# One of four delta blocks spread by matmul, du's buffer refilled in halves: a two-layer scan and convolution kernel

## The chip, the cores and the metric

The kernel runs on one core of one Trainium2 chip. The metric is device time in microseconds; three runs of the kernel before took 9750.04, 9746.74 and 9733.07 us, median 9746.74. All data are float32.

## The reference

Layer 0 is a selective scan over 8 tokens per pixel, forward and backward, on 4 images of 256 x 64 x 64; layer 1 is two snake-convolution blocks on its output. What the change touches is layer 0:

```python
xz = xf @ W_in                       # (pixels, 8 tokens, 32) -> 64 + 64
xp, z = (xz[..., :DIN], xz[..., DIN:])
xs = jnp.concatenate([xp, xp[:, ::-1]], axis=0)      # both directions
delta = jax.nn.softplus(dts + b_dt)                  # step size, per channel
def step(hst, inp):
    d_t, u_t, B_t, C_t = inp
    dA = jnp.exp(d_t[:, :, None] * A)                # 64 channels x 16 states
    hst = dA * hst + (d_t * u_t)[:, :, None] * B_t[:, None, :]
    y_t = jnp.einsum('bdn,bn->bd', hst, C_t)
    return (hst, y_t)
```

Then the gated output is projected back, normalized in groups and added to x. Layer 1 computes per block a convolution, two deformable convolutions along a row and along a column, and their fusion.

## The kernel before

The four images run one after the other; each has a scan (16 tiles of 256 pixels) and then layer 1. The steps below all lie in the scan. A tile is worked in 8 **groups**, each for 8 of the 64 channels with 16 states: 128 partitions by four **blocks** (one token and its mirror each) of 512 columns. Delta and du (delta times u) exist once per channel, on 32 partitions per block; a group needs each of its 8 channels repeated on 16 partitions. This repetition goes through DRAM: `keep` (L317) writes a tile's delta and du to `scr`, eight transfers of 128 KB; `spread` (L323) reads a group's rows back, repeated. Per group there are three such reads: block 0 of delta (256 KB), blocks 1 to 3 of delta (768 KB), all of du (1024 KB). `delta_s` and `du_s` are single buffers.

What the engines do in a group:

- SP issues the transfers in a written order (L355): for each step block 0 of the next group's delta once all exponentials of this group are done, du two groups ahead once the four products of the next group are done, and delta's other blocks once three exponentials of the next group are done.
- GpSimd multiplies du by the repeated B (`products`, L437, four times, into `g`) and later the states by C (`weigh_c`, L429).
- ScalarE computes the exponentials (`exps`, L860) in the order of blocks 3, 2, 1, 0, from `delta_s` into the PSUM banks `dec`. In its written order it does the exponentials of the next group's blocks 3, 2, 1 within a group, between evictions of `p_misc`, the one PSUM bank of all small matmuls.
- VectorE runs the scan itself, 16 dependent steps and one more per group, L1209 first and L1270 last. L1209 waits for the group's products and for the exponentials of blocks 3, 2 and 1; L1270 alone needs block 0.
- TensorE sums the weighted states (`gather_y`, L516; for groups 0 and 4 after the matmuls `skip` and `eye`) and does the next tile's projections through `p_misc`: two `w_in_x` in group 0, the tile's outputs `w_out`, `w_flip` in group 1, the step sizes `w_dts`, `w_dt` in group 2, `w_bc` in 3, `w_in_z` in 4, `sum_states` in 5, the four repeats copy_b in group 6 and copy_c in group 7. `misc_use` (L526) has five slots per group; slots 0 and 1 stand ahead of `gather_y`, 2 to 4 behind it.

All waits are semaphores written by hand; `chain` counts VectorE's 16 steps, `USED` names the step after which a block of `dec` is free (block 0: step 16, the last).

Of the kernel before, what the change touches and what calls it, by code (L numbers as in the profile page):

```python
# [5 lines left out]
def two_layer_program(nc, w, out):  # L6
# [18 lines left out]
    ARENA = 32256  # L25
    BLKS = QUADS
    RB = 8
# [4 lines left out]
    with ctx:  # L32
# [20 lines left out]
        gather = sb("gather", [P, GPH, 32])  # L53
        copy_b = sb("copy_b", [P, P])
# [59 lines left out]
        delta_s = carve(BLKS, WIDE)  # L114
# [50 lines left out]
        delta0_in = sem("delta0_in")  # L165
        du_in = sem("du_in")
# [70 lines left out]
        EXP_ORDER = (3, 2, 1, 0)  # L237
        D8 = 8
        PAIRS = TILES // 2
# [52 lines left out]
        def grid(a):  # L292
# [4 lines left out]
                   (w_bc, "W_BC"), (w_out, "W_out"), (w_flip, "W_flip"), (ds, "Ds"), (bdt2, "b_dt"), (w_cb, "W_CB"), (half32, "half32"), (eye, "ident"), (gather, "gather"),  # L297
# [9 lines left out]
        def _(sp):  # L307
# [15 lines left out]
            def spread(n, dst, buf, gi, first, end, landed):  # L323

                rows = scr[n, buf, gi // GPH, D8 * (gi % GPH):D8 * (gi % GPH) + D8, first:end, :]
                sp.dma_start(dst[:, first:end, :].rearrange("p q c -> p (q c)"),
                             rows.rearrange("d q c -> d (q c)").unsqueeze(0).broadcast_to(
                                 (P // D8, D8, (end - first) * WIDE))).then_inc(landed, 16)

            def spread_delta(buf, gi):  # L330
                spread(0, delta_s, buf, gi, 1, BLKS, delta_in)

            def spread_delta0(buf, gi):
                spread(0, delta_s, buf, gi, 0, 1, delta0_in)

            def spread_du(buf, gi):
                spread(1, du_s, buf, gi, 0, BLKS, du_in)

            def lead(T):

                sp.wait_ge(delta_ok, T.at(1, 1))
                keep(0, delta, 0)
                keep(1, du, 0)

            def first_spreads(T):
                sp.wait_ge(scr_in, T.at(128, 128))
                spread_delta(0, 0)
                spread_delta0(0, 0)
                spread_du(0, 0)
                sp.wait_ge(g_done, T.at(BLKS * GROUPS, BLKS))  # L350
                spread_du(0, 1)
                sp.wait_ge(exp_done, T.at(BLKS * GROUPS, 3))
                spread_delta(0, 1)

            def tile_steps(T, t, image):  # L355
                nb = 1 - T.buf
                for gi in range(GROUPS):
                    if gi == 0 and not (isinstance(t, int) and t >= TILES - 2):
                        sp.wait_ge(misc_full, T.at(PER, (2 * PER if T.first else PER + 8) + LEAD))
                        load(image, t + 2, T.buf)  # L360
                    if gi < 7 or not T.last:

                        sp.wait_ge(exp_done, T.at(BLKS * GROUPS, BLKS * gi + BLKS))
                        if gi == 6 and not T.last:
                            keep(1, du, nb, range(QUADS - 1, QUADS))
                            sp.wait_ge(scr_in, T.at(128, 256))
                        spread_delta0(*((T.buf, gi + 1) if gi < 7 else (nb, 0)))
# [7 lines left out]
                    if gi == 5 and not T.last:  # L375
                        sp.wait_ge(delta_ok, T.at(1, 2))
                        keep(0, delta, nb)
                        keep(1, du, nb, range(QUADS - 1))
# [38 lines left out]
        def _(pool):  # L417
# [40 lines left out]
        def _(pe):  # L458
# [46 lines left out]

            def outputs(T):
# [49 lines left out]
            def tile_steps(T, t):  # L556
                b, nb = T.buf, 1 - T.buf
                for gi in range(GROUPS):
# [7 lines left out]
                    for slot in (2, 3, 4):  # L566
                        misc_use(T, gi, slot)

# [12 lines left out]
            def lead(T):  # L581
# [3 lines left out]
                c_and_b(T, 0)  # L585
                sum_states(T)
# [191 lines left out]
            def one_image(image, nxt):  # L778
                lead(Tile(image * TILES, 0, 0))
# [17 lines left out]
        def _(act):  # L797
# [55 lines left out]
            def exps(T, gi, more, q, lead=False):  # L853

                if q == 3 or q == 0:
                    act.wait_ge(delta_in if q else delta0_in, T.at(16 * GROUPS, 16 * more + 16))
                if not lead:

                    act.wait_ge(chain, T.at(CPER * GROUPS, CPER * (more - 1) + USED[q]))
                fn(dec[:, q, :], delta_s[:, q, :], ACT.Exp, scale=a_neg[:, gi:gi + 1]).then_inc(exp_done, 1)  # L860
# [743 lines left out]
```

## Time and profile before

| | us |
|---|---|
| runs, median (lowest to highest) | 9746.74 (9733.07 to 9750.04) |
| the profiled execution | 9757.37 |
| its span | 9755.5 |
| VectorE busy | 7600.9 (78%) |
| TensorE busy | 6368.0 (65%) |
| GpSimd busy | 5300.1 (54%) |
| ScalarE busy | 3206.4 (33%) |

The profiled execution is 10.6 us longer than the median of the runs. Shares of the whole span mix two kinds of stages: four scans of about 1700 us, and layer 1 of about 700 us after each. A wait in one of them is read in that stage. "Idle before" is the time an engine stood still just ahead of an instruction, with what ended it; the granted clock is the share of TensorE's 2.4 GHz, and 0.50 is its lower level, 1.2 GHz.

### The profile page before, as it was taken

How to read it: one execution, taken by the hardware profiler on the slowest of the kernel's cores; microseconds unless marked ns; L12 is line 12 of the kernel's file. 1: busy time of each engine (PE TensorE's matmuls, PEld its weight loads, DVE VectorE, ACT ScalarE, POOL GpSimd, SP SyncE). 2: the span in 40 equal slices, each digit the busy share in tenths (PEclk: the TensorE clock that was granted, in tenths of full speed). 3: DMA queues.
4: the chain of work that ended last, by engine and by line, in shares of the span. 5: the costliest groups of instructions: out<-in, count | busy, mean ns of one | idle time of the engine just before them, and what ended most of it. 6: DMA issues, size and time to landing. Idle time of an engine off the chain costs nothing. (4 is left out here: it accounts for less than half of the span.)

```text
span 9755.5 us, 76094 instructions
## 1 busy us (share of the span) xinstructions
PE 6368.0 (65%) x13744; PEld 2048.7 (21%) x13744; DVE 7600.9 (78%) x11580; ACT 3206.4 (33%) x4647; POOL 5300.1 (54%) x4102
## 2 busy tenths in 40 slices
PE   5555555699655555469955555557995555554799
PEld 1111111244111111124411111112441111111344
DVE  6999999842699999984279999998417999999841
ACT  3333333212433433321233343332123333333122
POOL 5777777200577777710057777771006777777100
PEclk6666666899666666689966666658996566566899
DMA  5777777200577777720067777771006777777100
GB/s 144 170 169 172 167 170 166 69 8 15 136 170 172 170 170 172 167 61 8 15 145 170 171 169 170 173 168 52 8 15 151 170 171 171 171 170 168 45 8 17
DMA packets 295030, 1213.83 MB, mean 124 GB/s; under 512 B 35873, under 2 KB 54697, under 8 KB 227113
## 3 DMA queue, kind: packets, MB, share of 16 engines
q1 hardware_dynamic: 294696, 1210.68, 52.1%
q14 instruction: 282, 2.30, 0.1%
q8 instruction: 52, 0.85, 0.0%
HBM read 1126.65 MB, written 83.89 MB: 124 GB/s over the span
## 5 line engine op out<-in xcount | busy, mean ns | idle before, releaser
L437 POOL TENSOR_TENSOR arena<-arena 128x512 f32<-128x512 f32 x2048 | 2707.2, 1354 | 3288.5 <-DMA arena<-scr 2417.3
L429 POOL TENSOR_TENSOR arena<-arena 128x512 f32<-128x512 f32 x2048 | 2611.7, 1297 | 477.2 <-DVE arena L1267 181.1
L860 ACT ACTIVATE p_six<-arena,a_neg 128x512 f32<-128x512 f32 x2048 | 1363.0, 686 | 2516.6 <-DMA arena<-scr 1322.4
L522 PE MATMUL p_y<-arena,gather 128*32 128x512 f32 x4096 | 863.2, 931 | 1336.0 <-POOL arena L429 1336.0
L519 PE MATMUL p_y<-arena,skip 128*128 128x512 f32 x256 | 265.5, 1140 | 906.2 <-POOL arena L429 906.2
L1209 DVE TENSOR_TENSOR p_six<-p_six,arena 128x512 f32<-128x512 f32 x512 | 356.4, 696 | 450.9 <-ACT p_six L860 351.6
L504 PE MATMUL p_misc<-arena,copy_c 32*128 32x512 f32 x512 | 529.8, 1136 | 232.1 <-ACT arena L845 232.1
L504 PE MATMUL p_misc<-arena,copy_b 32*128 32x512 f32 x512 | 486.4, 1047 | 263.8 <-DVE arena L1179 135.0
L845 ACT ACTIVATE arena<-p_misc 128x512 f32<-128x512 f32 x512 | 304.5, 595 | 1054.7 <-PE p_misc L504 690.3
L1432 DVE TENSOR_TENSOR arena<-arena,img 128x512 f32<-128x512 f32 x64 | 44.1, 693 | 735.8 <-ACT arena L1020 735.8
L522 PEld LDWEIGHTS p_y<-arena,gather 128*32 128x32 f32 x4096 | 98.4, 134 | 2027.4 <-POOL arena L429 1839.6
L698 PE MATMUL p_six<-arena,wx 128*128 (+1 forms) x1152 | 500.9, 592 | 3.4 <-ACT arena L994 2.6
L660 PE MATMUL p_six<-img,wx 128*128 (+1 forms) x1152 | 500.1, 592 | 0.0
L1389 DVE COPY arena<-arena x32 | 13.8, 430 | 489.6 <-ACT arena L989 489.6
L469 PE MATMUL p_misc<-xt,w_in_x 128*128 128x512 f32 x256 | 251.9, 1086 | 200.2 <-ACT arena L806 178.1
L1217 DVE TENSOR_TENSOR p_six<-p_six,arena 128x512 f32<-128x512 f32 x512 | 357.8, 699 | 15.6
L1235 DVE TENSOR_TENSOR p_six<-p_six,arena 128x512 f32<-128x512 f32 x512 | 357.1, 697 | 15.4
L1227 DVE TENSOR_TENSOR p_six<-p_six,arena 128x512 f32<-128x512 f32 x512 | 356.1, 695 | 13.3
L1221 DVE TENSOR_TENSOR arena<-p_six,arena 128x512 f32<-128x512 f32 x512 | 353.2, 690 | 15.5
L1266 DVE TENSOR_TENSOR arena<-p_six,arena 128x512 f32<-128x512 f32 x512 | 353.2, 690 | 15.4
L1231 DVE TENSOR_TENSOR arena<-p_six,arena 128x512 f32<-128x512 f32 x512 | 353.0, 690 | 15.5
L1240 DVE TENSOR_TENSOR arena<-p_six,arena 128x512 f32<-128x512 f32 x512 | 353.0, 689 | 15.5
(161 smaller groups left out, 12032.2 us busy)
## 6 DMA issues: line engine op xcount, KB each, us to landing
arena<-scr SPq DMA_DIRECT2D x512, 1024.0 KB, 7.1
arena<-scr SPq DMA_DIRECT2D x512, 768.0 KB, 9.5
arena<-scr SPq DMA_DIRECT2D x512, 256.0 KB, 4.4
scr<-arena SPq DMA_DIRECT2D x512, 128.0 KB, 6.3
xt<-in_x_pair SPq DMA_DIRECT2D x64, 256.0 KB, 9.5
arena<-in_x SPq DMA_DIRECT2D x4, 4096.0 KB, 12.5
out<-arena SPq DMA_DIRECT2D x32, 512.0 KB, 2.8
wx<-in_block SPq DMA_DIRECT2D x8, 1920.0 KB, 10.7
```

The costliest lines, as they stand in the source:

```text
L429: nc.gpsimd.tensor_tensor(S[:, gi % 2, q, :], S[:, gi % 2, q, :], crep[:, buf, q, :], ALU.mult).then_inc(w_ready, 1)
L437: nc.gpsimd.tensor_tensor(g[:, gi % 2, q, :], du_s[:, q, :], brep[:, q, :], ALU.mult).then_inc(g_done, 1)
L504: mm(p_misc[:], wt[QS[q], :], bc[QS[q], :], start=True, stop=True).then_inc(misc_full, 1)
L522: i = mm(p_y[QS[q], :], gather[:, gi % GPH, :], S[:, gi % 2, q, :], start=False, stop=gi % GPH == GPH - 1)
L660: i = mm(p_dec[:, k, :], c1_conv[:, c, tap, :], img[:, c, rows(rb, tap // 3), tap % 3:tap % 3 + W], start=c == 0 and tap == 0, stop=c == C ...
L698: i = mm(p_dec[:, m, :], c2_conv[:, tap, P * m:P * m + P], hz[:, rows(rb, tap // 3), tap % 3:tap % 3 + W], start=tap == 0, stop=tap == 8)
L860: fn(dec[:, q, :], delta_s[:, q, :], ACT.Exp, scale=a_neg[:, gi:gi + 1]).then_inc(exp_done, 1)
L1209: m = k.step(tt(f[1], a[1], x[0], ALU.mult))
L1217: m = k.step(tt(f[2], a[2], s[1], ALU.mult))
L1221: m = k.step(tt(s[2], f[2], x[2], ALU.add))
L1227: m = k.step(tt(f[3], a[3], s[2], ALU.mult))
L1235: m = k.step(tt(pair(f[4]), pair(a[3]), pair(s[3])[:, ::-1, :], ALU.mult))
```

## The change

Block 0 of delta no longer goes through DRAM. A new weight `w_spread` (zeros and ones) repeats the group's 8 channels of block 0 from `delta` itself with one matmul into bank 0 of `dec`, and the exponential of block 0 reads and writes that bank. The remaining delta transfers are blocks 2 and 3 together (512 KB) and block 1 (256 KB); `delta_s` has three blocks. du is read in two halves of 512 KB, each asked for when two products are done, with a semaphore each. At a tile's turn all seven writes to `scr` are issued in step 5, ahead of group 7's delta, and block 1 of group 7 waits until all have landed.

```diff
+    BY_DMA = 3
...
             def spread_delta(buf, gi):
-                spread(0, delta_s, buf, gi, 1, BLKS, delta_in)
...
+                spread(0, delta_s[:, 1:BY_DMA, :], buf, gi, 2, BY_DMA + 1, delta_in)
+
+            def spread_delta1(buf, gi):
+                spread(0, delta_s[:, 0:1, :], buf, gi, 1, 2, delta1_in)
+
+            def spread_du(buf, gi, half):
+                spread(1, du_s[:, 2 * half:2 * half + 2, :], buf, gi, 2 * half, 2 * half + 2, du_in[half])
+
+            def keep_both(buf):
+                keep(0, delta, buf, range(1, BY_DMA + 1))
+                keep(1, du, buf)
...
-                        sp.wait_ge(g_done, T.at(BLKS * GROUPS, BLKS * gi + 2 * BLKS))
-                        spread_du(*to)
-                        sp.wait_ge(exp_done, T.at(BLKS * GROUPS, BLKS * gi + BLKS + 3))
+                        turn = gi == 5 and not T.last
+
+                        for half in range(2):
+                            sp.wait_ge(g_done, T.at(BLKS * GROUPS, BLKS * gi + BLKS + 2 * half + 2))
+                            spread_du(*to, half)
+                        if turn:
+                            sp.wait_ge(delta_ok, T.at(1, 2))
+                            keep_both(nb)
+                        sp.wait_ge(exp_done, T.at(BLKS * GROUPS, BLKS * gi + BLKS + (3 if turn else 2)))
                         spread_delta(*to)
...
+                        if turn:
+                            sp.wait_ge(scr_in, T.at(KEPT, 2 * KEPT))
+                        else:
+                            sp.wait_ge(exp_done, T.at(BLKS * GROUPS, BLKS * gi + BLKS + 3))
+                        spread_delta1(*to)
...
             def products(T, gi, more, b_free):
-                pool.wait_ge(du_in, T.at(16 * GROUPS, 16 * more + 16))
                 for q in range(BLKS):
+                    if q % 2 == 0:
+                        pool.wait_ge(du_in[q // 2], T.at(16 * GROUPS, 16 * more + 16))
...
+            def spread_delta(T, buf, gi, more, q, lead=False):
+
+                if not lead:
+                    pe.wait_ge(chain, T.at(CPER * GROUPS, CPER * (more - 1) + USED[q]))
+                mm(dec[:, q, :], w_spread[QS[q], gi % GPH, :], delta[QS[q], buf, gi // GPH, :],
+                   start=True, stop=True).then_inc(delta_mm, 1)
...
                     for slot in (2, 3, 4):
                         misc_use(T, gi, slot)
+                    if gi == 7 and not T.last:
+                        pe.wait_ge(delta_ok, T.at(1, 2))
+                    if gi < 7 or not T.last:
+                        spread_delta(T, b if gi < 7 else nb, (gi + 1) % GROUPS, gi + 1, 0)
...
+                if q in BY_PE:
+                    act.wait_ge(delta_mm, T.at(len(BY_PE) * GROUPS, len(BY_PE) * more + BY_PE.index(q) + 1))
...
+                src = dec[:, q, :] if q in BY_PE else delta_s[:, q - 1, :]
+                fn(dec[:, q, :], src, ACT.Exp, scale=a_neg[:, gi:gi + 1]).then_inc(exp_done, 1)
```

The new matmul stands at the end of TensorE's step of each group, behind slot 4. At the seam of groups 5 and 6 TensorE's row was, in the kernel before (`half` is sum_states):

```order
L500 MATMUL p_misc<-arena,half 128x512 [waits misc_free]
L464 REGISTER_ALU
L504 MATMUL p_misc<-arena,copy_b 128x512 [waits misc_free]
L516 REGISTER_ALU
L522 MATMUL p_y<-arena,gather 32x512 [waits w_ready]
L522 MATMUL p_y<-arena,gather 32x512 x3
L464 REGISTER_ALU
L504 MATMUL p_misc<-arena,copy_b 128x512 [waits misc_free]
```

In the changed kernel the same place reads (line numbers there are 14 to 21 higher):

```order
L514 MATMUL p_misc<-arena,half 128x512 [waits misc_free]
L523 REGISTER_ALU
L524 MATMUL p_six<-arena,w_spread 128x512 [waits chain]
L478 REGISTER_ALU
L518 MATMUL p_misc<-arena,copy_b 128x512 [waits misc_free]
L537 REGISTER_ALU
L543 MATMUL p_y<-arena,gather 32x512 [waits w_ready]
L543 MATMUL p_y<-arena,gather 32x512 x3
L478 REGISTER_ALU
L518 MATMUL p_misc<-arena,copy_b 128x512 [waits misc_free]
```

The first copy_b, which could run as soon as `p_misc` was free, now stands behind a matmul that waits for the last step of group 5. At the seam of groups 1 and 2 it is the step sizes (`w_dts`) that stood directly behind the outputs, in the kernel before:

```order
L511 MATMUL p_misc<-arena,w_flip 128x256 x2
L464 REGISTER_ALU
L479 MATMUL p_misc<-arena,w_dts 8x512 [waits misc_free]
L479 MATMUL p_misc<-arena,w_dts 8x512
L516 REGISTER_ALU
L522 MATMUL p_y<-arena,gather 32x512 [waits w_ready]
```

and in the changed one:

```order
L532 MATMUL p_misc<-arena,w_flip 128x256 x2
L523 REGISTER_ALU
L524 MATMUL p_six<-arena,w_spread 128x512 [waits chain]
L478 REGISTER_ALU
L493 MATMUL p_misc<-arena,w_dts 8x512 [waits misc_free]
L493 MATMUL p_misc<-arena,w_dts 8x512
L537 REGISTER_ALU
L543 MATMUL p_y<-arena,gather 32x512 [waits w_ready]
```

Here the step sizes and the gather behind them now follow the last step of group 1.

## Rows read from the trace of the kernel before

**Rows 1.** The page's costliest groups: line, engine, shapes, count | busy us, mean ns | idle before, releaser.

```profile
L437 POOL TENSOR_TENSOR arena<-arena 128x512 f32<-128x512 f32 x2048 | 2707.2, 1354 | 3288.5 <-DMA arena<-scr 2417.3
...
L860 ACT ACTIVATE p_six<-arena,a_neg 128x512 f32<-128x512 f32 x2048 | 1363.0, 686 | 2516.6 <-DMA arena<-scr 1322.4
...
L1209 DVE TENSOR_TENSOR p_six<-p_six,arena 128x512 f32<-128x512 f32 x512 | 356.4, 696 | 450.9 <-ACT p_six L860 351.6
```

**Rows 2.** Busy us of each engine in image 1's scan, granted clock, DMA share, GB/s.

```profile
2506.20:4207.00 1700.80, 918.64 (x1905) 225.94 (x1904) 1579.95 (x2357) 635.65 (x921) 1319.27 (x1020) 0.62 0.72 170
```

**Rows 3.** VectorE's timeline in one tile: start us, us, instruction, idle before it.

```profile
944.56 0.70 DVE L1209 TENSOR_TENSOR p_six<-p_six,arena 128x512 f32<-128x512 f32 x1 [0.57 <-ACT p_six L860]
...
956.83 0.70 DVE L1209 TENSOR_TENSOR p_six<-p_six,arena 128x512 f32<-128x512 f32 x1 [0.94 <-ACT p_six L860]
...
969.66 0.70 DVE L1209 TENSOR_TENSOR p_six<-p_six,arena 128x512 f32<-128x512 f32 x1 [0.98 <-ACT p_six L860]
...
1001.61 0.69 DVE L1209 TENSOR_TENSOR p_six<-p_six,arena 128x512 f32<-128x512 f32 x1
...
1014.30 0.69 DVE L1209 TENSOR_TENSOR p_six<-p_six,arena 128x512 f32<-128x512 f32 x1
...
1025.69 0.70 DVE L1209 TENSOR_TENSOR p_six<-p_six,arena 128x512 f32<-128x512 f32 x1
...
1039.36 0.70 DVE L1209 TENSOR_TENSOR p_six<-p_six,arena 128x512 f32<-128x512 f32 x1 [2.35 <-ACT p_six L860]
```

**Rows 4.** The page's DMA issues: count, KB each, median us to landing.

```profile
arena<-scr SPq DMA_DIRECT2D x512, 1024.0 KB, 7.1
arena<-scr SPq DMA_DIRECT2D x512, 768.0 KB, 9.5
```

**Rows 5.** GpSimd's timeline, the products made in group 1 of that tile.

```profile
950.65 4.97 POOL L437 TENSOR_TENSOR arena<-arena 128x512 f32<-128x512 f32 x4 [2.36 <-DMA arena<-scr]
```

**Rows 6.** TensorE's timeline in groups 1 and 2 of that tile.

```profile
948.35 2.07 PE L519 MATMUL p_y<-arena,skip 128*128 128x512 f32 x2 [2.98 <-POOL arena L429]
...
955.58 1.88 PE L479 MATMUL p_misc<-arena,w_dts 128*8 128x512 f32 x4 [0.81 <-ACT img L850]
```

**Rows 7.** TensorE's timeline in groups 5 and 7 of that tile.

```profile
1004.29 2.08 PE L519 MATMUL p_y<-arena,skip 128*128 128x512 f32 x2 [11.54 <-POOL arena L429]
...
1009.69 1.12 PE L500 MATMUL p_misc<-arena,half 128*128 128x512 f32 x2
...
1027.18 2.07 PE L504 MATMUL p_misc<-arena,copy_c 32*128 32x512 f32 x2 [0.69 <-ACT arena L845]
1029.18 1.94 PE L522 MATMUL p_y<-arena,gather 128*32 128x512 f32 x8
1031.05 2.07 PE L504 MATMUL p_misc<-arena,copy_c 32*128 32x512 f32 x2
```

**Rows 8.** ScalarE's timeline: evictions of outputs, step size, copy_b(1), copy_b(2), copy_c(2).

```profile
954.92 0.60 ACT L850 ACTIVATE img<-p_misc 128x512 f32 x1
...
963.66 0.69 ACT L819 ACTIVATE arena<-p_misc,bdt 128x512 f32<-128x512 f32 x1 [5.57 <-PE p_misc L484]
...
1021.02 0.60 ACT L845 ACTIVATE arena<-p_misc 128x512 f32<-128x512 f32 x1 [2.16 <-PE p_misc L504]
...
1023.78 0.60 ACT L845 ACTIVATE arena<-p_misc 128x512 f32<-128x512 f32 x1 [0.97 <-PE p_misc L504]
...
1037.47 0.58 ACT L845 ACTIVATE arena<-p_misc 128x512 f32<-128x512 f32 x1
```

**Rows 9.** Stretches of that tile; the granted clock is the third number from the end.

```profile
951.80:961.50 9.70, 5.75 (x29) 2.00 (x28) 8.58 (x16) 3.07 (x5) 8.74 (x8) 1.00 0.72 164
...
1008.00:1014.30 6.30, 4.47 (x13) 0.82 (x12) 6.27 (x11) 1.72 (x3) 4.09 (x4) 0.77 0.64 151
1014.30:1025.69 11.39, 7.57 (x15) 1.69 (x14) 11.05 (x19) 4.18 (x7) 10.11 (x9) 0.50 0.63 170
1025.69:1039.36 13.67, 10.07 (x17) 2.18 (x16) 11.05 (x17) 4.77 (x8) 7.48 (x7) 0.50 0.72 173
```

More of the change, by code:

```diff
@@ L237, in two_layer_program @@
         EXP_ORDER = (3, 2, 1, 0)
+        BY_PE = (0,)
         D8 = 8
+        KEPT = 16 * (BLKS + BY_DMA)
         PAIRS = TILES // 2
@@ L325, in spread @@
                 rows = scr[n, buf, gi // GPH, D8 * (gi % GPH):D8 * (gi % GPH) + D8, first:end, :]
-                sp.dma_start(dst[:, first:end, :].rearrange("p q c -> p (q c)"),
+                sp.dma_start(dst.rearrange("p q c -> p (q c)"),
                              rows.rearrange("d q c -> d (q c)").unsqueeze(0).broadcast_to(
@@ L330, in spread_delta @@
             def spread_delta(buf, gi):
-                spread(0, delta_s, buf, gi, 1, BLKS, delta_in)
[L333 to L337, printed above, removed]
+                spread(0, delta_s[:, 1:BY_DMA, :], buf, gi, 2, BY_DMA + 1, delta_in)
[6 more added lines that the diff above has]
+                keep(1, du, buf)
             def lead(T):
                 sp.wait_ge(delta_ok, T.at(1, 1))
-                keep(0, delta, 0)
-                keep(1, du, 0)
+                keep_both(0)
             def first_spreads(T):
-                sp.wait_ge(scr_in, T.at(128, 128))
+                sp.wait_ge(scr_in, T.at(KEPT, KEPT))
                 spread_delta(0, 0)
[L348 to L351, printed above, removed]
+                spread_delta1(0, 0)
+                for half in range(2):
+                    spread_du(0, 0, half)
+                for half in range(2):
+                    sp.wait_ge(g_done, T.at(BLKS * GROUPS, 2 * half + 2))
+                    spread_du(0, 1, half)
+                sp.wait_ge(exp_done, T.at(BLKS * GROUPS, 2))
+                spread_delta(0, 1)
                 sp.wait_ge(exp_done, T.at(BLKS * GROUPS, 3))
-                spread_delta(0, 1)
+                spread_delta1(0, 1)
             def tile_steps(T, t, image):
@@ L360, in tile_steps @@
                         load(image, t + 2, T.buf)
[L361 to L367, printed above, removed]
                     if gi < 6 or not T.last:
                         to = (T.buf, gi + 2) if gi < 6 else (nb, gi - 6)
-                        sp.wait_ge(g_done, T.at(BLKS * GROUPS, BLKS * gi + 2 * BLKS))
-                        spread_du(*to)
-                        sp.wait_ge(exp_done, T.at(BLKS * GROUPS, BLKS * gi + BLKS + 3))
-                        spread_delta(*to)
[L375 to L378, printed above, removed]
+                        turn = gi == 5 and not T.last
+                        for half in range(2):
+                            sp.wait_ge(g_done, T.at(BLKS * GROUPS, BLKS * gi + BLKS + 2 * half + 2))
[4 more added lines that the diff above has]
+                        sp.wait_ge(exp_done, T.at(BLKS * GROUPS, BLKS * gi + BLKS + (3 if turn else 2)))
+                        spread_delta(*to)
+                        if turn:
[3 more added lines that the diff above has]
+                        spread_delta1(*to)
             def one_image(image, nxt):
@@ L579, in begin, with lead @@
                     step_sizes_out(T, n - 3)
-            def lead(T):
+            def lead(T, image):
                 T.misc = 5
@@ L585, in lead @@
                 c_and_b(T, 0)
+                pe.wait_ge(h2_ok, image * (2 * BLOCKS) + 2)
+                pe.wait_ge(delta_ok, T.at(1, 1))
+                for q in (0,):
+                    spread_delta(T, 0, 0, 0, q, lead=True)
                 sum_states(T)
@@ L778, in one_image @@
             def one_image(image, nxt):
-                lead(Tile(image * TILES, 0, 0))
+                lead(Tile(image * TILES, 0, 0), image)
                 walk(pe, image, tile_steps)
@@ L1560 @@
     d["gather"] = gather
+    spread = np.zeros((128, 4, 128), np.float32)
+    for n in range(4):
+        spread[:, n, :] = rows[:, None] % 32 == 8 * n + rows[None, :] % 8
+    d["spread"] = spread
     d["ident"] = np.eye(128, dtype=np.float32)
```

21 lines of the change are left out of this document (11 added, 10 removed).

## The prediction

> **What bounds the kernel now.** I read the stages first. In the scan of one image VectorE is busy 1579.95 of 1700.80 us while the DMA engines show 0.72 and TensorE's granted clock averages 0.62 [rows 2]: VectorE is the limit, with a few per cent of gaps. The groups of instructions say where the gaps lie: almost all of VectorE's idle time stands before L1209, the first step of each group, 450.9 us in the whole run, and 351.6 us of it was ended by ScalarE's exponentials (L860) [rows 1]. That sum over 64 tiles, 5.5 us a tile, is all that the change can win in the scan, some 3.6%. Those exponentials themselves wait, and so does GpSimd's product L437, mostly for `arena<-scr` transfers [rows 1].
>
> Next I took one tile apart, the one whose group 1 starts at 944.56. Its waits before L1209 are 0.57 us (group 1), 0.94 (group 2), 0.98 (group 3), under 0.1 (group 7) and 2.35 (group 0 of the next tile) [rows 3]. Its loop over the transfers is plain: GpSimd waits 2.36 us for du, then works 4.97 us [rows 5]; only then is du's 1 MB asked for again, and it needs 7.1 us, with delta's 768 KB landing behind it after 9.5 us [rows 4]. 7.1 + 4.97 = 12.1 us, where VectorE alone needs 11.3 (12.27 less its 0.94 in group 1).
>
> **The change part by part.** *Transfers.* Per group 2 MB become 1.75 MB, and du's first half is asked for after two products instead of four, some 2.5 us earlier. Per half the loop is about 2.5 us of products and at most the 7.1 us of the old full transfer: 9.6 us, below 11.3. Delta's two blocks are asked for after the exponential of block 2, block 1 after its own, so both have most of a group. I take the DMA waits as gone: up to 4.9 us in this tile. If halves land no sooner than wholes, nothing is won (rival D). At the turn of a tile, SP issues seven writes to `scr` ahead of group 7's delta and waits for their landing before block 1. Behind that wait stand the next tile's du halves. It costs nothing as long as group 7's exponentials wait longer for TensorE, as below; cover gone, it is bounded by 0 and the 7.1 us of one transfer for the last of them.
>
> *Exponential in place.* The same 2048 activations of 686 ns [rows 1], one in four now read from PSUM; ScalarE is far from full, so 0. Block 0's result is needed only by the last step of its group, so the extra matmul ahead of it hides by itself.
>
> *The matmul.* This is where it costs. 128 per image have the shape of the copies (32 rows, 128x512), for which a row shows 2.07 us at clock 0.50, and 2.00 us until the next can start [rows 7, 9]. It stands at the end of TensorE's step and waits for L1270, the last step of the group, which directly precedes the next L1209 where nothing waits; I start the matmul 0.14 us after that L1209. So what used to run ahead of the group's end is now queued behind it, and ScalarE waits for that in its own order. Two stretches of the tile feel it.
>
> *Groups 6 to 0.* Before, copy_b(0) was done ahead of group 6. Now from S6 = 1014.30: the matmul starts at 1014.44, copy_b(0) at 1016.44, the gather at 1018.44, copy_b(1) at 1020.31 (1.87 after a gather, 1029.18 to 1031.05 [rows 7]), and its eviction 2.1 later, at 1022.45 instead of 1021.02. The next eviction is 2.76 later (1021.02 to 1023.78 [rows 8]), 1025.21, and L1209 of group 7 follows 1.91 behind that (1023.78 to 1025.69 [rows 3, 8]): 1027.12, so 1.4 late. In group 7 a further matmul sits between copy_b(3) and copy_c(0): copy_b(3) at 1025.86 (the eviction's 0.60 [rows 8] behind 1025.21), matmul 1027.86, copy_c(0) 1029.86, gather 1031.86, copy_c(1) 1033.73, evicted at 1035.84, copy_c(2) evicted at 1038.60 against 1037.47, L1209 1.89 later: 1040.49 against 1039.36. So instead of winning 2.35 us the stretch loses 1.1. Bounds: 0, if the clock is still up when it begins (it falls inside 1008.0 to 1014.3, mean 0.77 [rows 9]), to +1.2. I take +0.8, nearer to the upper end, since groups 6 and 7 run at 0.50 from end to end [rows 9].
>
> The Trainium skill ("TensorE: Matmul & The Clock Gate", "Why this matters for your kernels") would have it otherwise: sustained matmul work without gaps brings the full clock, and the added matmuls close gaps. By that the stretch would lose its wait (rival C). Here copy_c, gather and copy_c follow each other without a gap from 1027.18 to 1033.1, and 1025.69 to 1039.36 is granted 0.50 [rows 7, 9], so I do not count on it.
>
> *Groups 1 to 3.* GpSimd no longer runs late, so skip starts 2.68 after L1209 as in group 5 (1001.61 to 1004.29 [rows 3, 7]) and not 3.79 (944.56 to 948.35 [rows 3, 6]). From skip to the eviction of the outputs took 6.57 (948.35 to 954.92), to L1209 of group 2 another 1.91 [rows 3, 6, 8]: S2 = S1 + 11.2, and up to 12.1 when the clock rises later; I take 11.8. Group 2's step sizes (w_dts) ran at 955.58, ahead of S2. Now the matmul waits until S1 + 11.4 and w_dts follows at 12.4: 1.88 us with the clock up [rows 6], about 3.8 with it down. Gather (from S2 + 2.6) and one w_dt matmul (2.0) then put the first step-size eviction at S1 + 18.4, clock up for w_dts, and S3 lies 6.00 behind that (963.66 to 969.66 [rows 3, 8]): S1 + 24.4, and 27.0 if matmul and w_dts both run at half clock; 23.2 is the floor, with no waits. Before: 25.10. The clock was up from 951.8 to 961.5 [rows 9], 6.6 us past the start of the outputs' eviction [rows 8], but in group 5 it fell within 3.5 us of the last matmul (1009.69 + 1.12 [rows 7] to 1014.3). I take 24.7, near the former: -0.4, from -1.9 to +1.9.
>
> *Group 0 to 1* has no such queue: -0.6, its whole wait. Groups 3 to 5 had none and keep 0: there the matmul delays evictions that have over a group's slack.
>
> *Sum.* Per tile -0.6 - 0.4 + 0.8 = -0.2 us; over the 56 tiles with both stretches -11. Each image's last tile projects nothing for a next one and wins about 2 of its waits (0.57 + 0.94 + 0.98): -8. Each image's start reads 256 KB less before the first exponential, which I put at -1.5 (0 to -2.4, the difference of the 9.5 and 7.1 rows): -6. There the matmul waits for `h2_ok` and `delta_ok` ahead of sum_states, but the copies behind it wait for the exponentials anyway: 0. The spread table is one more load at the start, under 1 us. Together -25: 9757.4, the profiled execution (span 9755.5), gives about 9732. That execution lies 10.6 above the median 9746.7, so against the median: 9722, and I say **9720 us**, -0.3%. What one measurement of this kernel can tell from no change is about 0.2%, 20 us.
>
> **The rivals.** *A, slower: half clock in both stretches.* The clock falls before group 2's step sizes, S3 comes at S1 + 27.0, and S6 to 0 costs 1.1: -0.6 + 1.9 + 1.1 = +2.4 per tile, 56 times = +134, less the 14 of the ends: 9867. It decides where w_dts ends later than about S1 + 15; then S3 falls behind the old 25.1. For it: the fall in group 5 [rows 9]. Against: those 6.6 us of full clock past the outputs.
> *B: groups 1 to 3 lose all waits*, because the clock stays up over gather and w_dt too: -0.6 - 1.9 + 0.8 = -1.7, 56 times -95, ends -14: about 9638.
> *C: the clock is up in groups 6 and 7 as well*, since the added matmul fills the gaps between the copies: -0.6 - 0.4 - 2.4 = -3.4, 56 times -190, ends -14: about 9543. The 0.50 of rows 9 speaks against. It is the time to which the page of the Trainium skill named above would lead.
> *D: the change does not relieve the transfers*, halves landing as late as wholes: waits of groups 1 to 3 stay, 0.8 is added at the turn: +45, about 9790.
>
> **How the numbers follow.** The forecast, within 45 us either way, 0.45; A and what lies towards it 0.27; B 0.15; C 0.07; D 0.06. Of the forecast's 0.45 about 0.24 lies below -20 us, 0.18 within 20 us, 0.03 above. Faster: 0.24 + 0.15 + 0.07 = 0.46, and 0.01 for a weak D; same 0.18 + 0.03 from the near side of A = 0.21; slower 0.32. The range goes from just under B (9600) to A (9865), leaving out C and what lies beyond A. The forecast's own range is 9675 to 9765.
>
> **What would show it.** L437's wait for DMA nearly gone, and L860's for `arena<-scr` with it; L1209's wait still some 300 us in all, ended by ScalarE, but in groups 2, 3, 7 and 0. TensorE's rows: the new matmul at the end of each group, 2.07 us where the clock is 0.50. Group 6 to group 0 of the next tile near 25.8 us (25.06 before), group 1 to 3 near 24.7, group 0 to 1 at 11.8. It is wrong if group 6 to 0 comes below 24 us (the copies do not queue, or the clock rises), if w_dts runs at 3.8 us (A), or if exponentials still wait for `scr` (D).

## The result, and the profile after

The changed kernel takes 9577.01 us (median of four runs, 9574.95 to 9580.26) against 9748.39 for the kernel before on the same chip: ratio 0.9824, 95% interval 0.9807 to 0.9841, some 171 us less. The forecast was 9720; the direction was right, the size was not, and the time lies below the range's lower end. The profiled execution has a span of 9578.5 us (9755.5 before), so 177 us are to be found.

The page of the kernel after, the groups that answer to [rows 1]; L524 is the new matmul, the second L892 the new in-place exponential, and VectorE's first step is now L1241 (the last step is L1302):

```profile
L451 POOL TENSOR_TENSOR arena<-arena 128x512 f32<-128x512 f32 x2048 | 2741.9, 1370 | 2224.7 <-DMA arena<-scr 2211.4
...
L524 PE MATMUL p_six<-arena,w_spread 32*128 32x512 f32 x1024 | 968.4, 1043 | 1717.3 <-DVE p_six L1302 1714.0
L892 ACT ACTIVATE p_six<-arena,a_neg 128x512 f32<-128x512 f32 x1536 | 1032.2, 689 | 1472.8 <-DVE p_six L1267 688.8
...
L1241 DVE TENSOR_TENSOR p_six<-p_six,arena 128x512 f32<-128x512 f32 x512 | 355.6, 695 | 279.9 <-ACT p_six L892 155.5
...
L892 ACT ACTIVATE p_six<-p_six,a_neg 128x512 f32<-128x512 f32 x512 | 337.1, 658 | 452.5 <-PE p_six L524 451.8
```

The exponentials now wait 65.1 us for `arena<-scr` instead of 1322.4, and VectorE's idle time before its first step fell from 450.9 to 279.9 us: 171 of the 177 us. GpSimd's wait for DMA fell only from 2417.3 to 2211.4 us, but most of that lies between the images. Read in image 1's scan alone, the groups of instructions of the kernel before say (idle before, and what ended it):

```profile
L437 POOL TENSOR_TENSOR arena<-arena 128x512 f32<-128x512 f32 x508 | 670.6, 1353 | 268.5 <-DMA arena<-scr 247.6 <-ACT arena L845 20.9
...
L860 ACT ACTIVATE p_six<-arena,a_neg 128x512 f32<-128x512 f32 x508 | 338.0, 686 | 611.5 <-DMA arena<-scr 331.0 <-DVE p_six L1258 108.1 <-DVE p_six L1235 75.3
```

and those of the kernel after, in the same scan (2461.0 to 4109.2):

```profile
L451 POOL TENSOR_TENSOR arena<-arena 128x512 f32<-128x512 f32 x508 | 680.5, 1371 | 2.7 <-DMA arena<-scr 2.7
...
L892 ACT ACTIVATE p_six<-arena,a_neg 128x512 f32<-128x512 f32 x381 | 256.4, 689 | 355.1 <-DVE p_six L1267 171.5 <-DVE p_six L1290 109.4 <-DVE p_six L1275 71.2
```

The stage itself, answering to [rows 2], and the DMA issues, answering to [rows 4]:

```profile
2461.00:4109.20 1648.20, 1078.15 (x2149) 278.01 (x2148) 1568.24 (x2339) 637.39 (x920) 1312.28 (x1015) 0.63 0.57 153
```
```profile
arena<-scr SPq DMA_DIRECT2D x1536, 512.0 KB, 4.7
arena<-scr SPq DMA_DIRECT2D x512, 256.0 KB, 4.9
```

The DMA engines' share is 0.57 instead of 0.72, and the transfers land after 4.7 and 4.9 us instead of 7.1 and 9.5. TensorE is busy 1078 us instead of 919 in a shorter scan, at the same granted clock (0.63 and 0.62).

Where the time went, from the starts of VectorE's first steps, as means over tiles 2 to 14 of each image (52 tiles):

| stretch | before | after | predicted after |
|---|---|---|---|
| group 0 to 1 | 12.40 | 11.70 | 11.8 |
| group 1 to 3 | 25.13 | 23.62 | 24.7 |
| group 3 to 6 | 43.77 | 43.86 | unchanged |
| group 6 to 0 | 25.17 | 24.78 | 25.8 |
| tile | 106.46 | 103.95 | -0.2 |

Over tiles 2 to 15 of each image (56) the starts give -146 us; each image's last tile gave 4.2 us up to its last group (-17 in all), each first tile 1.6 (-7), and what lies before, between and after the scans 7: together the 177. The mean of groups 6 to 0 hides two kinds of tiles: where the next tile begins at the top of the loop over tile pairs (20 of the 56) the stretch rose from 25.39 to 25.78, elsewhere (36) it fell from 25.07 to 24.21.

The tile whose group 6 starts at 1097.61 shows what became of the stretch that the prediction took to be a loss. TensorE's timeline there:

```profile
1097.76 1.28 PE L524 MATMUL p_six<-arena,w_spread 32*128 32x512 f32 x2 [4.13 <-DVE p_six L1302]
1098.84 1.91 PE L518 MATMUL p_misc<-arena,copy_b 32*128 32x512 f32 x2
1100.68 1.94 PE L543 MATMUL p_y<-arena,gather 128*32 128x512 f32 x8
1102.54 2.07 PE L518 MATMUL p_misc<-arena,copy_b 32*128 32x512 f32 x2
...
1108.05 1.21 PE L518 MATMUL p_misc<-arena,copy_b 32*128 32x512 f32 x1 [0.69 <-ACT arena L874]
1108.98 1.21 PE L524 MATMUL p_six<-arena,w_spread 32*128 32x512 f32 x1
1109.07 1.05 PE L518 MATMUL p_misc<-arena,copy_b 32*128 32x512 f32 x1
1109.99 1.06 PE L524 MATMUL p_six<-arena,w_spread 32*128 32x512 f32 x1
1110.85 2.03 PE L518 MATMUL p_misc<-arena,copy_c 32*128 32x512 f32 x2
```

Its granted clock (the figure before the DMA share) in three stretches:

```profile
1097.61:1099.00 1.39, 1.25 (x3) 0.64 (x4) 1.39 (x4) 0.00 (x0) 0.86 (x2) 0.85 1.05 374
1099.00:1109.66 10.66, 9.29 (x18) 2.36 (x17) 9.65 (x15) 4.14 (x7) 9.90 (x8) 0.50 0.58 157
1109.66:1123.19 13.53, 12.08 (x21) 2.68 (x18) 11.06 (x18) 5.37 (x10) 9.93 (x8) 0.50 0.60 158
```

Two things differ from the prediction's chain. The first matmul takes 1.08 us until the next, since the clock is still up (0.85) when it starts; copy_b(1) stands at +4.93 us instead of +6.01. And in group 7 the matmul starts at 1108.98, inside copy_b(3) (1108.05 to 1110.12): the two matmuls, two instructions each, overlap in time, and copy_c(0) follows 2.80 us behind copy_b(3)'s start where the prediction summed 4.00. Then VectorE's timeline at the end of this tile:

```profile
1120.30 0.69 DVE L1302 TENSOR_TENSOR p_six<-p_six,arena 128x512 f32<-128x512 f32 x1
1123.19 0.70 DVE L1241 TENSOR_TENSOR p_six<-p_six,arena 128x512 f32<-128x512 f32 x1 [2.19 <-issue]
```

The three exponentials that it needs were done by 1121.32 (ScalarE's row begins at 1120.03 and takes 1.29 us); what ended this wait is "issue". The tile pairs are a loop (the first and last pair of an image are written out, six passes lie between), and this is the top of that loop. So all kernels below are read for three things: the clock at group 6's start, the overlap in group 7, and the loop's top.

### The profile page after: what moved, and what is told of

The parts are those of the page before. It is cut to its first block and busy times, and to the rows that moved or that the text cites. A ratio compares the mean times of both kernels' runs of the same rounds, so it can differ in the third digit from the quotient of the medians.

```text
span 9578.5 us, 79532 instructions
## 1 busy us (share of the span) xinstructions
PE 7040.4 (74%) x14768; PEld 2263.9 (24%) x14768; DVE 7592.3 (79%) x11580; ACT 3213.0 (34%) x4647; POOL 5306.8 (55%) x4102
## 5 line engine op out<-in xcount | busy, mean ns | idle before, releaser
L451 POOL TENSOR_TENSOR arena<-arena 128x512 f32<-128x512 f32 x2048 | 2741.9, 1370 | 2224.7 <-DMA arena<-scr 2211.4
L524 PE MATMUL p_six<-arena,w_spread 32*128 32x512 f32 x1024 | 968.4, 1043 | 1717.3 <-DVE p_six L1302 1714.0
L892 ACT ACTIVATE p_six<-arena,a_neg 128x512 f32<-128x512 f32 x1536 | 1032.2, 689 | 1472.8 <-DVE p_six L1267 688.8
L543 PE MATMUL p_y<-arena,gather 128*32 128x512 f32 x4096 | 894.0, 940 | 176.5 <-POOL arena L442 175.6
L524 PEld LDWEIGHTS p_six<-arena,w_spread 32*128 32x128 f32 x1024 | 230.8, 279 | 2157.6 <-DVE p_six L1302 2142.0
L518 PE MATMUL p_misc<-arena,copy_b 32*128 32x512 f32 x512 | 517.9, 1112 | 124.1 <-ACT arena L874 118.8
L1241 DVE TENSOR_TENSOR p_six<-p_six,arena 128x512 f32<-128x512 f32 x512 | 355.6, 695 | 279.9 <-ACT p_six L892 155.5
L892 ACT ACTIVATE p_six<-p_six,a_neg 128x512 f32<-128x512 f32 x512 | 337.1, 658 | 452.5 <-PE p_six L524 451.8
```

What stands on the lines that cost most here:

```text
L518: mm(p_misc[:], wt[QS[q], :], bc[QS[q], :], start=True, stop=True).then_inc(misc_full, 1)
L524: mm(dec[:, q, :], w_spread[QS[q], gi % GPH, :], delta[QS[q], buf, gi // GPH, :], start=True, stop=True).then_inc(delta_mm, 1)
L543: i = mm(p_y[QS[q], :], gather[:, gi % GPH, :], S[:, gi % 2, q, :], start=False, stop=gi % GPH == GPH - 1)
L892: fn(dec[:, q, :], src, ACT.Exp, scale=a_neg[:, gi:gi + 1]).then_inc(exp_done, 1)
L1241: m = k.step(tt(f[1], a[1], x[0], ALU.mult))
```

## The experiments

Ratios are to the kernel before on the same chip, with 95% intervals; the stretches are means over the same 52 tiles.

| kernel | ratio | 0 to 1 | 1 to 3 | 6 to 0 |
|---|---|---|---|---|
| the change | 0.9824 (0.9807 to 0.9841) | 11.70 | 23.62 | 24.78 |
| e1_halves | 0.9882 (0.9865 to 0.9898) | 11.70 | 23.81 | 25.90 |
| e2_whole_du | 0.9871 (0.9855 to 0.9888) | 11.70 | 23.70 | 26.00 |
| e3_no_spread | 0.9780 (0.9764 to 0.9797) | 11.70 | 23.87 | 24.20 |
| e4_all_rows | 0.9882 (0.9866 to 0.9899) | 11.70 | 23.48 | 26.20 |
| e5_unrolled | 0.9782 (0.9768 to 0.9795) | 11.70 | 23.49 | 24.17 |
| e6_copies_early | 0.9793 (0.9778 to 0.9808) | 11.69 | 23.81 | 24.24 |
| e7_both | 0.9686 (0.9673 to 0.9700) | 11.68 | 23.81 | 22.44 |
| e8_halves_unrolled | 0.9830 (0.9815 to 0.9845) | 11.70 | 23.77 | 24.69 |
| e9_no_overlap | 0.9911 (0.9897 to 0.9924) | 11.70 | 23.95 | 25.87 |
| e10_delta_early | 1.0000 (0.9991 to 1.0009) | 11.98 | 25.97 | 25.00 |
| e11_no_matmul | 0.9789 (0.9776 to 0.9802) | 11.70 | 23.54 | 24.22 |
| e12_before_copies | 1.0067 (1.0052 to 1.0083) | 12.83 | 25.40 | 25.29 |

### Each half of the change alone

```diff
# e1_halves, on the kernel before
-                        sp.wait_ge(g_done, T.at(BLKS * GROUPS, BLKS * gi + 2 * BLKS))
-                        spread_du(*to)
+                        for half in range(2):
+                            sp.wait_ge(g_done, T.at(BLKS * GROUPS, BLKS * gi + BLKS + 2 * half + 2))
+                            spread_du(*to, half)
```

> The kernel before with one part of the change alone: du read in two halves of 512 KB, each asked for after two products; all four blocks of delta still go through DRAM, no matmul is added. Theory M (the waits of groups 0 to 3 were those of du's loop, and the change's matmul has little to do with the gain): group 0 to 1 about 11.8 us, group 1 to 3 about 23.8 us as in the kernel after (25.1 before), group 6 to 0 about 25.1 as before; 56 tiles at -0.6 and -1.3 are -106, the last tiles and starts some -20: about 9620. Rival (it takes the 256 KB less per group as well, since halves land no sooner while 2 MB a group are moved): group 1 to 3 stays above 24.6, about 9710.

```diff
# e2_whole_du, on the kernel after
-                        for half in range(2):
-                            sp.wait_ge(g_done, T.at(BLKS * GROUPS, BLKS * gi + BLKS + 2 * half + 2))
-                            spread_du(*to, half)
+                        sp.wait_ge(g_done, T.at(BLKS * GROUPS, BLKS * gi + 2 * BLKS))
+                        spread_du(*to)
```

> The changed kernel with du read whole again (1 MB after all four products); block 0 of delta by matmul as in the change. Theory M: du's loop of 7.1 us of transfer and 4.97 us of products stays longer than a group, so group 1 to 3 stays near 25 us and GpSimd's products wait for transfers as before; about 9710. Rival (256 KB less per group shorten du's transfer enough, or the matmul itself brings the gain by the clock): group 1 to 3 near 23.7, 9600 or less.

Measured 0.9882 and 0.9871. Theory M held for the first and fell for the second: either half alone takes the waits of groups 0 to 3, and together they cannot take them twice. At the tile's turn it is not so: group 6 to 0 is 25.90 and 26.00 us with one half, longer than before, and 24.78 with both. Image 1's scan in e1_halves:

```profile
L441 POOL TENSOR_TENSOR arena<-arena 128x512 f32<-128x512 f32 x508 | 680.7, 1372 | 49.8 <-DMA arena<-scr 49.6
...
L864 ACT ACTIVATE p_six<-arena,a_neg 128x512 f32<-128x512 f32 x507 | 340.0, 688 | 565.5 <-DVE p_six L1239 189.6 <-DMA arena<-scr 142.3 <-DVE p_six L1262 97.1
```

and in e2_whole_du:

```profile
L447 POOL TENSOR_TENSOR arena<-arena 128x512 f32<-128x512 f32 x508 | 675.9, 1361 | 105.8 <-DMA arena<-scr 105.2
...
L888 ACT ACTIVATE p_six<-arena,a_neg 128x512 f32<-128x512 f32 x381 | 255.7, 688 | 368.2 <-DVE p_six L1263 151.5 <-DVE p_six L1286 104.1 <-DVE p_six L1271 64.5
```

In e2_whole_du du still lands after 7.1 us and is multiplied in 4.9, the loop of 12.1 us from which the prediction started, and yet VectorE waits 0.00, 0.45 and 0.15 us before groups 1, 2 and 3 (0.00, 0.47 and 0.08 after the change). So that loop alone was not the limit. This half is itself several edits (the matmul, 256 KB less per group, delta asked for earlier and in two pieces, the place of the writes), which no run takes apart but for the asking:

```diff
# e10_delta_early, on the kernel before (spread_delta is now blocks 2 and 3)
-                        sp.wait_ge(exp_done, T.at(BLKS * GROUPS, BLKS * gi + BLKS + 3))
+                        sp.wait_ge(exp_done, T.at(BLKS * GROUPS, BLKS * gi + BLKS + 2))
                         spread_delta(*to)
+                        sp.wait_ge(exp_done, T.at(BLKS * GROUPS, BLKS * gi + BLKS + 3))
+                        spread_delta1(*to)
```

> The kernel before with one thing of the change alone: delta's blocks 2 and 3 are asked for as soon as their exponentials are done, block 1 after its own, instead of all three after the third. du stays whole, block 0 goes through DRAM, no matmul. Two theories on what VectorE waited for in groups 0 to 3. Theory delta (the 768 KB asked for at a group's end landed 9.5 us later; e1_halves and e2_whole_du both bring that to 7.0 and 7.1 us, and e2_whole_du lost the waits with du's loop unchanged): blocks 2 and 3 are asked for some 0.6 to 2 us earlier, group 1 to 3 falls from 25.1 to under 24.3, ratio about 0.990 to 0.994. Theory du (the prediction's: du's 7.1 us of transfer and 4.97 us of products are longer than a group): nothing changes, ratio 1.00.

Measured 1.0000: asking for delta earlier, with as many bytes and du whole, gives nothing. Group 0 to 1 gained 0.4 and group 1 to 3 lost 0.8. In image 1's scan du's products (L446) now ended 56.4 us of VectorE's waits, where they had ended 22.4, all of it ahead of the image's first group:

```profile
L1218 DVE TENSOR_TENSOR p_six<-p_six,arena 128x512 f32<-128x512 f32 x128 | 89.0, 696 | 113.4 <-POOL arena L446 56.4 <-ACT p_six L869 50.7 <-DVE p_six L1279 2.8
```

So neither single transfer's turn was the limit: asked for earlier, delta hands the wait to du. Smaller pieces of du (e1_halves) or e2_whole_du's half relieve both. Which of the two transfers comes last, and why, stays open.

### What the matmul costs

```diff
# e3_no_spread, on the kernel after
-                    if gi == 7 and not T.last:
-                        pe.wait_ge(delta_ok, T.at(1, 2))
-                    if gi < 7 or not T.last:
-                        spread_delta(T, b if gi < 7 else nb, (gi + 1) % GROUPS, gi + 1, 0)
```

> The changed kernel without the matmul that spreads block 0 of delta (left out in every tile but for each image's first group; the exponential in place then reads what VectorE left in its bank, so its values are not the reference's). What is gone against the kernel after is the matmul's whole price. Theory P (the prediction's pricing, 2 us in series for each matmul in groups 6 and 7 and 1 to 2 us ahead of the step sizes): group 6 to 0 falls from 24.8 to about 22.9, group 1 to 3 to the floor of 23.2: -2.3 per tile, 56 times -130: about 9450. Theory M (the matmul is cheap: GpSimd's product holds copy_b(0)'s eviction anyway, and group 7's matmul runs beside copy_b(3)): at most 0.6 us per tile, 9540 to 9577.

Measured 0.9780 with the matmul left out (its results are not the reference's): the matmul's whole price is 0.44%, some 43 us (35 of them in the four scans), not 130. In groups 1 to 3 there is no price at all: 23.87 us without it, 23.62 with it. In groups 6 to 0 it is 0.58 us a tile.

```diff
# e4_all_rows, on the kernel after (table: zero outside block 0's rows)
-                mm(dec[:, q, :], w_spread[QS[q], gi % GPH, :], delta[QS[q], buf, gi // GPH, :],
+                mm(dec[:, q, :], w_spread[:, gi % GPH, :], delta[:, buf, gi // GPH, :],
```

> The changed kernel with the spreading matmul over all 128 rows (weights of zero for the 96 rows of the other blocks) in place of the 32 rows of block 0; same result, same place in the order. In the kernel after the 32-row matmul of group 7 shows in the trace beside copy_b(3), which uses other 32 rows. Theory M (two matmuls on different rows run side by side, on the same rows one after the other): the matmul of group 7 then starts only when copy_b(3) is done, copy_c(0) about 1 us later, group 7 to 0 longer by 0.5 to 1.0 us: +28 to +56, about 9615. Rival 1 (the overlap is worth nothing, copy_c(0) waits for copy_b(3)'s eviction anyway): 9577. Rival 2 (128 rows keep TensorE's granted clock up in groups 6 and 7): under 9540, with 1.00 instead of 0.50 there.

Measured 0.9882, 6 to 0 at 26.20 us. TensorE's timeline, in a tile whose group 6 starts at 581.20:

```profile
581.35 2.08 PE L524 MATMUL p_six<-arena,w_spread 128*128 128x512 f32 x2 [4.74 <-DVE p_six L1302]
583.36 2.07 PE L518 MATMUL p_misc<-arena,copy_b 32*128 32x512 f32 x2
585.36 1.94 PE L543 MATMUL p_y<-arena,gather 128*32 128x512 f32 x8
587.22 2.07 PE L518 MATMUL p_misc<-arena,copy_b 32*128 32x512 f32 x2
...
592.74 2.07 PE L518 MATMUL p_misc<-arena,copy_b 32*128 32x512 f32 x2 [0.69 <-ACT arena L874]
594.74 2.08 PE L524 MATMUL p_six<-arena,w_spread 128*128 128x512 f32 x2
```

This is the prediction's chain within 0.03 us: copy_b(0) at +2.16 (predicted 2.14), the gather at +4.16 (4.14), copy_b(1) at +6.02 (6.01), group 7 at +12.79 (12.82). The matmul of group 7 now starts 2.00 us behind copy_b(3), when that is done. Rival 2 did not occur: groups 6 and 7 are granted 0.51 and 0.50 on average (0.53 and 0.50 after the change).

```diff
# e9_no_overlap, on the kernel after
+                    if gi == 6 and not T.last:
+                        pe.wait_ge(misc_full, T.at(PER, 2 * PER + LEAD + 14))
```

> The changed kernel, where in group 6 TensorE waits until copy_b(3) is done before it starts the matmul that spreads block 0 for group 7. The matmul keeps its 32 rows, its place in the order and its result; only running beside copy_b(3) is forbidden. Theory M (the prediction's 4.0 us for copy_b(3) and this matmul one after the other are 2.8 us side by side, since they use different 32 rows): copy_c(0) starts about 1.0 us later, group 7 to 0 takes 1.0 us longer in the tiles away from the loop's top, some 0.3 at the top, where VectorE's branch comes last: 56 times +0.6 = +35, ratio to the kernel before about 0.986 (0.9824 for the change). Rival (copy_c(0) waits for copy_b(3)'s eviction anyway, and the prediction missed by the clock alone): 0.982.

Measured 0.9911, +0.87% against the change, more than the +0.35 expected. TensorE at the seam of groups 6 and 7:

```profile
590.06 2.07 PE L518 MATMUL p_misc<-arena,copy_b 32*128 32x512 f32 x2 [0.69 <-ACT arena L876]
592.26 2.07 PE L524 MATMUL p_six<-arena,w_spread 32*128 32x512 f32 x2
594.13 1.91 PE L518 MATMUL p_misc<-arena,copy_c 32*128 32x512 f32 x2
```

copy_c(0) now follows copy_b(3)'s start by 4.07 us, 2.80 in the kernel after. Group 6 to 0 is 1.09 us longer, some 60 of the 85 us; another 0.33 is in groups 1 to 3, which the edit does not touch and for which no run gives a reason.

Both runs together with the clock: I sorted tiles 2 to 15 of each image (56) by whether the clock was up 0.5 us into group 6, and took the first tiles of pairs, whose stretch does not end at the loop's top. Group 6 to 0 is then 23.78 us (clock up) and 24.63 (down) in the kernel after, 25.34 and 26.18 in e4_all_rows, 25.03 and 25.77 in e9_no_overlap. With the clock down and nothing overlapping the prediction's working gave 26.19. The clock was up in 36 of the 56 tiles in the kernel after, in 15 in e4_all_rows and in 9 in e9_no_overlap, so part of what these two lose is the clock's.

### The loop's top, and the copies

```diff
# e5_unrolled, on the kernel after
-            with eng.Fori(1, PAIRS - 1) as tp:
...
+            for t in range(TILES):
+                tile_steps(Tile(base, t, t % 2, first=t == 0, last=t == TILES - 1), t)
```

> The changed kernel with the loop over pairs of tiles written out, so that no engine branches back within a scan; nothing else differs. In the kernel after, 20 of VectorE's first steps (5 per image, each at the top of that loop) wait 45.2 us in all for nothing but issue; in tiles of the other parity group 0 waits 0.85 us, at the loop's top 1.82. Theory M (VectorE's own branch back takes 2.8 us, which the longer wait of the kernel before used to cover, so it is now the last to come at the loop's top): the 20 waits fall to those of the other parity, -20 to -30 us: ratio to the kernel before about 0.980 (0.9824 for the change). Rival (the wait at the loop's top is that of the copies and transfers like in the other tiles): no change, 0.982.

Measured 0.9782, 0.42% under the change (some 41 us, more than expected). Group 0's mean wait in the first tile of a pair (20 of the 28 are at the loop's top) fell from 1.82 to 0.86 us, that of the second tiles stayed (0.85 and 0.84). Some of the rest is in the waits before groups 2 and 7, 0.35 us a tile less.

```diff
# e6_copies_early, on the kernel after
+        COPIES = {(4, 2): ((1, 0),), (4, 3): ((1, 1), (1, 2)), (6, 1): ((0, 0),), (6, 2): ((0, 1),),
+                  (6, 4): ((0, 2),), (7, 1): ((0, 3),), (7, 2): ((1, 3),)}
...
-                if gi == 6 and slot > 0:
-                    repeat(T, copy_b, slot - 1)
-                if gi == 7 and slot > 0:
-                    repeat(T, copy_c, slot - 1)
+                for wt, q in COPIES.get((gi, slot), ()):
+                    repeat(T, copy_c if wt else copy_b, q)
```

> The changed kernel with three of the four copy_c moved from group 7 to group 4, where VectorE has work for 19.9 us and does not wait, and the copies that stay spread out: copy_b(0), (1) and (2) in group 6, the last behind the exponentials, copy_b(3) and copy_c(3) in group 7. Theory M (what is left of the waits before groups 7 and 0, 0.80 and 1.33 us by the mean of the steady tiles, is the queue of copies through one PSUM bank): group 6 to 0 falls from 24.8 to about 23.4, less at the tiles at the loop's top, where VectorE's branch stays; 56 times -1.1 to -1.4: -62 to -78, ratio about 0.975. Rival (those waits come from GpSimd or from the transfers at the tile's turn): unchanged, 0.982; worse than that if group 4 now makes VectorE wait.

Measured 0.9793, -0.31% and less than half of the expected gain. Away from the loop's top the waits before groups 7 and 0 are gone; at the top VectorE waits longer. What ended the idle time before its first step, in the kernel after and in e6_copies_early (us, times):

```profile
  ACT p_six L892: 155.5, 158
  POOL arena L451: 77.6, 4
  issue: 45.2, 20
```
```profile
  issue: 91.0, 20
  ACT p_six L892: 87.6, 66
```

The copies' wait was replaced by the branch's, which doubled from 2.3 to 4.6 us each. Hence the two edits together:

> The edits of the last two together: copies moved to group 4 and the loop over tiles written out. If both theories hold, group 6 to 0 comes to 22.6 us, the time VectorE needs by itself, in all tiles: 56 times -2.1 = -118, ratio about 0.970, faster than either kernel. If the branch costs nothing, as e6_copies_early; if the copies don't matter, as e5_unrolled.

Measured 0.9686 (9449.14 us), faster than both kernels: group 6 to 0 is 22.44 us, VectorE's own time, and no "issue" is left among its waits. Alone the edits had brought 0.42% and 0.31%, together 1.4%.

> The kernel before with du in halves (e1_halves) and the loop over tiles written out. In e1_halves group 0 waits 3.84 us at the loop's top and 2.14 us in the other tiles; VectorE's first instruction there follows its branch 5.3 us later (2.9 us in the kernels before and after). Theory M (in e1_halves the instruction fetch behind the branch comes late because the transfers of the turn are ahead of it): without the branch the 20 tiles lose 1.7 us each, -34: ratio about 0.9847 (0.9882 for e1_halves). Rival (the wait at the loop's top is for transfers, and VectorE's branch only shows where nothing else waits): 0.988.

Measured 0.9830 (e1_halves 0.9882): theory M's forecast held here too, group 0's mean wait in the first tile of a pair fell from 3.84 to 1.76 us. That the transfers of the turn delay the fetch is not shown by it.

> As e7_both (copies moved to group 4, loop over tiles written out, du in halves), but without the matmul: all of delta goes through DRAM as in the kernel before. Theory M (with the copies out of the way the matmul takes nothing off VectorE's path; either part of the change is enough for groups 0 to 3, and group 6 to 0 needs only the copies and the loop): group 6 to 0 about 22.5 us, ratio 0.968 to 0.971 as e7_both (0.9686). Rival (at a tile's turn 2 MB per group and the writes to DRAM are too much, block 0 arrives late): group 6 to 0 above 23.5, ratio 0.977 or more.

Measured 0.9789: the rival's time held, its reason did not. With copies and loop out of the way group 0 still waits 1.71 us on average, but what comes late is not block 0: at the turn the exponential of block 3, the first of its group, waits for `arena<-scr` in 46 of the 56 tiles (143.5 us in all; in e7_both in none), block 0's practically never. du's halves are in both kernels; so the rest of the change, the matmul with 256 KB less to transfer and the new order of delta's transfers and of the writes, earns 1% there (0.9686 with it). Which of these does it was not separated.

> The kernel before with the copies moved and the loop over tiles written out as in e7_both, and nothing of the change: du whole, all of delta through DRAM. Theory M (the waits of groups 7 and 0 are the copies' and the branch's, those of groups 1 to 3 the transfers', and the two are separate): group 6 to 0 falls from 25.2 towards 22.6, group 1 to 3 stays at 25.1: 56 times -2.4 = -134, ratio about 0.986. Rival (at the turn the transfers come last as well, so that moving copies only uncovers them): group 6 to 0 stays above 24.5, ratio 0.993 or more.

Measured 1.0067, slower than before: the rival held. Without the change the waits of the turn are the transfers' as well: block 3's exponential waits there for `arena<-scr` in 53 of the 56 tiles, 219 us in all (45 tiles and 118 us in the kernel before), so moving the copies only uncovers them. Why groups 0 to 3 became slower too, no run shows. The order matters: copies and loop become the limit only once the transfers are relieved.

## Why the prediction missed, point by point

*VectorE is the limit and its wait before the first step is all there is to win*: held; 171 of 450.9 us were won, and 171 is the gain. *Transfers' waits gone*: held, 247.6 to 2.7 us for the products in image 1's scan. Its reason did not hold: the loop of 7.1 + 4.97 = 12.1 us is still there in e2_whole_du, where VectorE hardly waits in groups 1 to 3.

*Exponential in place costs nothing; group 0 to 1 wins its whole wait; groups 3 to 5 unchanged*: held (11.70 against 11.8; 43.86 against 43.77).

*Groups 1 to 3, -0.4*: this term was mis-sized, -1.5 measured. Up to the step sizes it came as written: over 56 tiles group 2 began at +11.78 behind group 1 (predicted 11.8) and w_dts at +12.42 (12.4). What failed is the chain behind it. The first w_dt took 1.12 to 1.25 us in every one of these tiles and not 2.0, the first step-size eviction came at +17.29 (18.4), and group 3 then waited only 0.08 us: it began 11.86 behind group 2, where the prediction had 12.9. In 33 of the 56 tiles the clock stayed up over w_dts (1.88 us). In others it fell and came back in time, as in the tile whose group 1 starts at 300.39:

```profile
312.81 2.06 PE L493 MATMUL p_misc<-arena,w_dts 128*8 128x512 f32 x3
...
315.39 1.86 PE L543 MATMUL p_y<-arena,gather 128*32 128x512 f32 x5
317.18 1.12 PE L498 MATMUL p_misc<-arena,w_dt 8*128 8x512 f32 x2
319.65 1.42 PE L498 MATMUL p_misc<-arena,w_dt 8*128 8x512 f32 x2 [1.35 <-ACT arena L849]
```

There the granted clock averages 0.60 from 312.80 to 316.40 and 0.73 from 316.40 to 323.69, the first eviction came at +17.95, and group 3 began at +23.30 with no wait. This is close to rival B's outcome for this term (-1.9 there).

*Groups 6 to 0, +0.8*: the step that failed most, -0.4 measured. "The matmul, 2.00 us until the next can start" was taken in series and at half clock both times. Series is wrong in group 7: side by side with copy_b(3) it is worth 1.1 to 1.5 us (e9_no_overlap, e4_all_rows against the kernel after, clock down in all). Half clock is wrong in 36 of 56 tiles at group 6's start, 0.85 us each. The bounds, 0 to +1.2, covered the clock but not the overlap. The prediction's own rows showed such an overlap: in [rows 7] eight gather matmuls of 128x512, each writing 32 columns, take 1.94 us together, the time of two. The Trainium skill ("TensorEngine Tiling (Array Packing)", "Key Properties") says that tiles of the array work independently and that different ones can run matmuls in parallel; copy_b(3) and the matmul of block 0 use different 32 rows, and the trace agrees: 1108.98 lies inside 1108.05 to 1110.12. At group 6's start the matmul stands ahead of copy_b(0), which uses the same rows, and there it is in series. A third thing worked the other way and was not in the sum either: the loop's branch, which keeps the mean at -0.4 where the tiles away from the loop's top show -0.9.

*Rival C* (full clock in groups 6 and 7 because the matmul fills gaps): not so. Group 7 of the tile shown is granted 0.50 from end to end, and group 6 from 1099.00 on. The total came near its 9543, by other ways. *Rivals A and D* did not occur. *The wait left over, "some 300 us in all, ended by ScalarE"*: 279.9, but ScalarE ended only 155.5 of it. The nearness is luck: a gain of 25 us would have left some 425 of the 450.9.

*Ends*: last tiles -17 (predicted -8), before, between and after the scans -7 (predicted -6); first tiles, -7, were not in the sum.

## What to carry to other kernels

Before an added matmul is priced in series, look whether the matmuls around it use other rows or columns of the array; eight matmuls in the time of two in a profile row are the sign. Run each half of a change alone: here each took the same waits in groups 0 to 3, and only both together shortened the turn (group 6 to 0). Only then were the copies and the loop worth an edit: on the old kernel it made things slower (1.0067), on the changed one it brought the gain to 3.1%. When a wait shrinks, ask what it had covered; here a loop's branch.

## What the runs showed of the hardware that had not been expected

Two 32-row matmuls on different rows overlap: from copy_b(3)'s start to copy_c(0)'s, with the spread of block 0 between them, it is 2.80 us, and 4.07 us with the spread held back until copy_b(3) was done.

VectorE's branch back to the top of the tile loop is not free: 20 waits ended by "issue", 45.2 us in the kernel after, 97.3 in e2_whole_du and 91.0 in e6_copies_early, none where the loop was written out, and none in the kernel before, where ScalarE's exponentials came as late (2.2 to 3.0 us of wait at the same 20 places). The Trainium skill ("Runtime: NRT & Kernel Launch", "Instruction fetch mechanics") says that a taken branch to a page of instructions that is not held must be fetched by DMA first. The trace agrees: in the kernel after, an instruction packet of 8 KB on queue q14 begins 2.2 to 2.5 us before the step at each of the 20 tops, and none there in the 24 other tiles inside the loop or in e5_unrolled; for which engine it is, the record does not tell. In the kernel after it begins 1.0 us behind VectorE's branch on average, in e6_copies_early 2.9 and in e2_whole_du 3.2. So most of what makes a branch cost 2.3 us in one kernel and 4.9 in another lies ahead of this packet; what holds it back was not settled.
